# Pairwise waits for the gathers of a graph aggregation, and expert lists built inside the expert rounds with two threshold bits per round

## The diff under test

In the aggregation the limit of three gathers in flight goes. Instead, GpSimd waits in front of every group with an odd number until both gathers of the group in front of it have landed, and doesn't wait for a landing in front of an even group. A group's two gathers count on one semaphore, so SyncE waits once per group.

In layer 0's experts the threshold search handles two bits per round: three candidates are compared and counted at once, in 15 rounds. The loads of the first two experts' weights are issued at the start of the choice. The lists of three experts are built in front of the rounds; each of the other 13 is built inside a round, by VectorE between its other work and by TensorE in the middle of the second product.

```diff
-IN_FLIGHT = 3
...
-        gathered = [[sem(f"gathered{r}_{j}") for j in range(J)] for r in range(SLOTS)]
+        gathered = [sem(f"gathered{r}") for r in range(SLOTS)]
...
                     r = g % SLOTS
                     if g >= SLOTS:
                         pool.wait_ge(slot_free, g - SLOTS + 1)
+                    if g % 2 == 1:
+                        pool.wait_ge(gathered[(g - 1) % SLOTS], (g - 1) // SLOTS * (16 * J) + 16 * J)
                     for j in range(J):
                         n = g * J + j
-                        if n >= IN_FLIGHT:
-                            f, i = divmod(n - IN_FLIGHT, J)
-                            pool.wait_ge(gathered[f % SLOTS][i], (f // SLOTS + 1) * 16)
                         pool.indirect_dma_start(zg[:, r, j, :], None, k.z_rows[:, :],
-                                                bass.IndirectOffsetOnAxis(k.src_groups[:, n:n + 1], 0)).then_inc(gathered[r][j], 16)
+                                                bass.IndirectOffsetOnAxis(k.src_groups[:, n:n + 1], 0)).then_inc(gathered[r], 16)
 
...
                 for g in range(NGR):
-                    for j in range(J):
-                        sp.wait_ge(gathered[g % SLOTS][j], (g // SLOTS + 1) * 16)
+                    sp.wait_ge(gathered[g % SLOTS], (g // SLOTS + 1) * (16 * J))
                     sp.sem_inc(group_ready, 1)
                     if AHEAD <= g < AHEAD + NGR - SLOTS:
                         free(g - AHEAD)
...
-        at_least = sb("at_least", [P, E0, NT], F32)
-        count = sb("count", [P, E0], F32)
-        flag = sb("flag", [P, E0], F32)
+        at_least = sb("at_least", [P, 3, E0, NT], F32)
+        count = sb("count", [P, 3, E0], F32)
+        flag = sb("flag", [P, 3, E0], F32)
+        digit = sb("digit", [P, E0], F32)
+        step_bits = sb("step_bits", [P, 15, 3], I32)
...
         with nc.Block() as block:
+            @block.sync
+            def _(sp):
+                w1, w2, b1, b2 = k.chosen_weights
+                sp.dma_start(b1[:, :, :], I["L0_ffn_b1T"]).then_inc(k.b_loaded, 16)
+                for u in range(2):
+                    sp.dma_start(w1[:, u, :, :], I["L0_ffn_w1"].rearrange("e (c p) n -> e p c n", p=P)[u]).then_inc(k.w_loaded[u], 16)
+                    sp.dma_start(w2[:, u, :, :], I["L0_ffn_w2"].rearrange("e (c p) n -> e p c n", p=P)[u]).then_inc(k.w_loaded[u], 16)
+                    sp.dma_start(b2[:, u, :], I["L0_ffn_b2"][u].partition_broadcast(P)).then_inc(k.w_loaded[u], 16)
+
...
-                per = 6
-                with dve.Fori(0, 30) as b:
+                pairs = k.bits[:, :].rearrange("p (r b) -> p r b", b=2)
+                v.tensor_copy(step_bits[:, :, 0], pairs[:, :, 1])
+                v.tensor_copy(step_bits[:, :, 1], pairs[:, :, 0])
+                chain(v.tensor_tensor(step_bits[:, :, 2], pairs[:, :, 0], pairs[:, :, 1], ALU.bitwise_or))
+
+                per = 7
+                with dve.Fori(0, 15) as b:
                     chain.enter(b, per)
-                    bit = k.bits[:, bass.ds(b, 1)].to_broadcast([P, E0])
-                    chain(v.tensor_tensor(cand[:, :], thr[:, :], bit, ALU.bitwise_or))
-                    chain(v.tensor_tensor(at_least[:, :, :], aff[:, :, :], bcast_last(cand[:, :].bitcast(F32), NT), ALU.is_ge))
-                    chain(v.tensor_reduce(count[:, :], at_least[:, :, :], AX, ALU.add))
+                    bits = step_bits[:, bass.ds(b, 1), :].rearrange("p a d -> p (a d)")
+                    low = step_bits[:, bass.ds(b, 1), 0:1].rearrange("p a d -> p (a d)").to_broadcast([P, E0])
+                    chain(v.tensor_tensor(cand[:, :, :], thr[:, :].unsqueeze(1).to_broadcast([P, 3, E0]), bcast_last(bits, E0), ALU.bitwise_or))
+                    chain(v.tensor_tensor(at_least[:, :, :, :], aff[:, :, :].unsqueeze(1).to_broadcast([P, 3, E0, NT]),
+                                          bcast_last(cand[:, :, :].bitcast(F32), NT), ALU.is_ge))
+                    chain(v.tensor_reduce(count[:, :, :], at_least[:, :, :, :], AX, ALU.add))
                     dve.sem_inc(to_pe, 1)
...
-                    chain(v.tensor_scalar(flag[:, :], k.ps[0][:, 0:E0], float(CAP), None, ALU.is_ge))
-                    chain(v.tensor_tensor(bit_set[:, :], flag[:, :], bit, ALU.mult))
+                    chain(v.tensor_scalar(flag[:, :, :], k.ps[0][:, 0:3 * E0].rearrange("p (d e) -> p d e", d=3), float(CAP), None, ALU.is_ge))
+                    chain(v.tensor_reduce(digit[:, :], flag[:, :, :].rearrange("p d e -> p e d"), AX, ALU.add))
+                    chain(v.tensor_tensor(bit_set[:, :], digit[:, :], low, ALU.mult))
                     chain(v.tensor_tensor(thr[:, :], thr[:, :], bit_set[:, :], ALU.bitwise_or))
-                chain.leave(30)
+                chain.leave(15)
...
-        with nc.Block() as block:
-            @block.vector
-            def _(dve):
-                v = nc.vector
-                dve.sem_inc(list_summed, 2)
-                with dve.Fori(0, E0 // 2) as i:
-                    for u in range(2):
-                        dve.wait_ge(list_summed, i * 2 + (u + 1))
-                        at = place[:, :, :].rearrange("p e t -> p (e t)")[:, bass.ds((i * 2 + u) * NT, NT)]
-                        v.tensor_tensor(placed[:, u], bcast_last(at, PQ), k.iota_bf[:, 0:PQ].unsqueeze(1).to_broadcast([P, NT, PQ]),
-                                        ALU.is_equal).then_inc(placed_ready, 1)
-
...
-                with sp.Fori(0, ER) as i:
+                with sp.Fori(0, ER - 1) as i:
                     for u in range(U):
 
                         sp.wait_ge(y_ready, i * (U * Q0) + (u * Q0 + Q0))
-                        e = i * U + u
+                        e = i * U + (u + U)
                         sp.dma_start(w1[:, u, :, :], I["L0_ffn_w1"].rearrange("e (c p) n -> e p c n", p=P)[e]).then_inc(w_loaded[u], 16)
                         sp.dma_start(w2[:, u, :, :], I["L0_ffn_w2"].rearrange("e (c p) n -> e p c n", p=P)[e]).then_inc(w_loaded[u], 16)
-                        sp.wait_ge(y_done, i * (U * Q0) + (u * Q0 + Q0))
+                        sp.wait_ge(y_done, i * (U * Q0) + (u * Q0 + Q0 + U * Q0))
                         sp.dma_start(b2[:, u, :], I["L0_ffn_b2"][e].partition_broadcast(P)).then_inc(w_loaded[u], 16)
...
-                def body(i, last):
+
+                def place_list(n, b):
+                    at = k.place[:, :, :].rearrange("p e t -> p (e t)")[:, bass.ds(n * NT, NT)]
+                    v.tensor_tensor(placed[:, b], bcast_last(at, PQ), k.iota_bf[:, 0:PQ].unsqueeze(1).to_broadcast([P, NT, PQ]),
+                                    ALU.is_equal).then_inc(placed_ready, 1)
+
+                def read_list(n, b):
+                    dve.wait_ge(list_copied, n + 1)
+                    at = bass.ds(n * Q0, Q0)
+                    v.tensor_tensor(part[:, 1, :], listed[:, b, :, 4], listed[:, b, :, 3], ALU.add)
+                    chain(v.scalar_tensor_tensor(part[:, 0, :], listed[:, b, :, 1], float(P), listed[:, b, :, 0], ALU.mult, ALU.add))
+                    v.tensor_tensor(gates[:, at], part[:, 1, :], listed[:, b, :, 2], ALU.add)
+                    chain(v.tensor_copy(tokens[:, at], part[:, 0, :]))
+
+                def body(i, lists, last):
                     for u in range(U):
                         e = i * U + u
+                        if u < lists:
+                            dve.wait_ge(list_summed, e + (AHEAD0 - 1))
+                            place_list(e + AHEAD0, (u + AHEAD0) % 2)
                         dve.wait_ge(added_all, i * U + (u + 1))
                         v.tensor_copy(add_tok[:, u, :], tokens[:, bass.ds(e * Q0, Q0)]).then_inc(add_tok_ready, 1)
                         dve.wait_ge(w_loaded[u], i * 48 + 48)
                         for q in range(Q0):
-                            dve.wait_ge(y_ready, i * (U * Q0) + (u * Q0 + q + 1 + U * Q0))
+                            dve.wait_ge(y_ready, i * (U * Q0) + (u * Q0 + q + 1))
                             if q == 0 and not last:
                                 v.tensor_copy(gather_tok[:, u, :], tokens[:, bass.ds(e * Q0 + U * Q0, Q0)]).then_inc(gather_tok_ready, 1)
                             chain(v.tensor_tensor(y[:, u, q, :], k.ps[4 + q][0:PQ, :], b2[0:PQ, u, :], ALU.add))
                             v.tensor_scalar(y[:, u, q, :], y[:, u, q, :], gate_col(e, q), None, ALU.mult).then_inc(y_done, 1)
-                with dve.Fori(0, ER - 1) as i:
-                    chain.enter(i, U * Q0)
-                    body(i, False)
-                chain.leave(ER - 1)
-                body(ER - 1, True)
+                        if u < lists:
+                            read_list(e + AHEAD0, AHEAD0 + u)
+
+                dve.sem_inc(added_all, U)
+                dve.sem_inc(y_done, U * Q0)
+                place_list(0, 0)
+                place_list(1, 1)
+                read_list(0, 0)
```

(149 more changed lines are left out.)

## What the kernel has to compute

```python
# graph attention, both layers: 60000 gathered rows, summed by destination
alpha = ex / denom[dst]
msg = alpha[:, :, None] * z[src]
out = jax.ops.segment_sum(msg, dst, num_segments=N)
...
# layer 0 experts (16): each expert chooses its k best tokens
affinity = softmax(x @ gate_weight).transpose(0, 2, 1)
gating, index = jax.lax.top_k(affinity, k)          # k = 468 here
x_in = jnp.take_along_axis(x[:, None, :, :], index[..., None], axis=2)
h = gelu(x_in @ w1[e] + b1[e])
x_e = h @ w2[e] + b2[e]
out = out.at[index].add(gating[..., None] * x_e)
```

## Baseline

| what | value |
|---|---|
| median of 3 runs | 3991.73 us (3988.21 to 4001.29) |
| the profiled execution, and its span | 3983.49 us, 3981.8 us |
| mean granted TensorE clock | 0.872 |
| engines' busy share of the span | PE 73%, DVE 60%, POOL 40%, ACT 23% |
| gathers of both aggregations, GpSimd | 940, 890.6 us busy, 745.4 us idle in front of them |
| middle of an aggregation, 700 to 900 us | PE 156.28 us busy, DVE 142.00, POOL 129.76; clock 1.00; DMA share 0.64, 181 GB/s |
| threshold search, 30 rounds | first operation starts at 1486.22 us, that of the last round at 1582.45 us |
| list building, 1600 to 1712 us | PE 63.78 us busy, DVE 85.81; clock 0.50; DMA share 0.10 |
| middle of the expert rounds, 1800 to 2000 us | PE 200.00 us busy, DVE 36.12, ACT 34.65, POOL 73.96; clock 1.00 |

### Profiler output for the unedited kernel

How to read it: one execution, slowest core, us unless ns; L and a number is a source line. 1 busy time by engine, 2 the same in 40 slices (tenths; PEclk the granted TensorE clock), 3 DMA queues, 4 the chain that set the end, 5 groups by cost and what they waited for, 6 DMA issues and landing times. The chain is left out here.

```text
span 3981.8 us, 56555 instructions
## 1 busy us (share of the span) xinstructions
PE 2925.0 (73%) x12336; PEld 1944.0 (49%) x12337; DVE 2375.1 (60%) x4106; ACT 932.9 (23%) x2417; POOL 1575.2 (40%) x1595
## 2 busy tenths in 40 slices
PE   5968657777776872689997697837877787438990
PEld 2434346666664541544443343425666666336660
DVE  5777777676776865911111503486777776984444
ACT  2100023333334640011111210003333333421210
POOL 0676046666661000023332166406666665002216
PEclk9988779999998875589998898869999999559995
DMA  4326246666662210055654526306666665143337
GB/s 148 88 85 107 80 121 179 179 183 177 183 180 80 76 67 0 0 153 145 156 158 88 150 84 137 99 14 176 181 185 179 180 180 168 58 148 111 124 108 241
DMA packets 330649, 513.26 MB, mean 129 GB/s; under 512 B 172484, under 2 KB 177860, under 8 KB 329744
## 3 DMA queue, kind: packets, MB, share of 16 engines
q0 software_dynamic: 113824, 311.79, 29.3%
q1 hardware_dynamic: 92720, 194.54, 14.2%
q10 hardware_dynamic: 123840, 3.94, 1.8%
HBM read 423.20 MB, written 86.92 MB: 128 GB/s over the span
## 5 line engine op out<-in xcount | busy, mean ns | idle before, releaser
L898 POOL DMA_INDIRECT aggregate_zg<-z_rows,src_groups x940 | 890.6, 947 | 745.4 <-SPq L906 273.8
L932 DVE TENSOR_TENSOR aggregate_msg<-aggregate_zg,bank 128x1024 f32<-128x1024 f32 x528 | 643.4, 1219 | 401.1 <-SPq L911 399.5
L965 PE MATMUL bank<-aggregate_msg,aggregate_onehot 128*128 128x260 f32 x2816 | 720.8, 400 | 203.9 <-DVE aggregate_msg L932 169.2
L965 PEld LDWEIGHTS bank<-aggregate_msg,aggregate_onehot 128*128 128x128 f32 x2816 | 514.0, 192 | 293.8 <-issue 227.8
L862 ACT COPY acc<-bank x530 | 313.9, 592 | 790.3 <-PE bank L952 787.7
L369 POOL DMA_INDIRECT front_d<-src_scores,src_chunks x320 | 315.1, 985 | 262.3 <-DMA src_scores<-s_src 91.2
L1619 POOL DMA_INDIRECT exp_xg<-hn_rows,exp_gather_tok x64 | 66.6, 1041 | 648.1 <-DVE exp_gather_tok L1643 484.0
L965 PE MATMUL bank<-aggregate_msg,s_src 128*128 128x260 f32 x704 | 201.8, 409 | 96.6 <-DVE aggregate_msg L932 92.0
L666 PE MATMUL bank<-front_w,front_table 128*120 128x512 bf16 x960 | 249.5, 399 | 20.2 <-DVE front_w L545 20.2
L927 DVE TENSOR_SCALAR aggregate_onehot<-bank,step_base,dst_groups 128x128 f32<-128x128 f32 x704 | 254.6, 403 | 2.6 <-PEq L957 1.9
L1710 PE MATMUL bank<-exp_w,exp_h_t 128*117 128x512 f32 x512 | 222.5, 592 | 0.7 <-ACT exp_h_t L1677 0.7
(11 more groups left out here) (373 smaller groups left out, 4443.6 us busy)
## 6 DMA issues: line engine op xcount, KB each, us to landing
exp_w<-in_L_ffn_w SPq DMA_DIRECT2D x32, 1024.0 KB
slot_out<-exp_y SPq DMA_DIRECT2D x66, 256.0 KB
z_rows<-front_z SPq DMA_DIRECT2D x60, 256.0 KB, 2.0
hn_rows<-fin_xn SPq DMA_DIRECT2D x20, 768.0 KB, 3.5
aggregate_zg<-z_rows,src_groups POOLq DMA_INDIRECT x940, 3.7
front_early<-src_key SPq DMA_DIRECT2D x16, 640.0 KB, 3.9
front_early<-src_tile SPq DMA_DIRECT2D x16, 640.0 KB, 4.0
front_edge<-src_key SPq DMA_DIRECT2D x16, 640.0 KB, 4.0
```

What stands on the lines that cost most here:

```text
L898: pool.indirect_dma_start(zg[:, r, j, :], None, k.z_rows[:, :], bass.IndirectOffsetOnAxis(k.src_groups[:, n:n + 1], 0)).then_inc(gathered[ ...
L932: v.tensor_tensor(msg[:, m, :, 0:HD].rearrange("p u (h d) -> p u h d", d=DH), z, bcast_last(scale[n % COEF].rearrange("p (u h) -> p u h", ...
L965: nc.tensor.matmul(k.banks[:, bank(t, half), 0:HW].rearrange("p a n -> p (a n)"), lanes_of(n % OS, j), msg[:, m, j * 2 + half, :], start=F ...
```

## On the chip

Run time went up by 12.2%.

| | before | after |
|---|---|---|
| median | 3989.94 us | 4478.63 us |
| ratio, 95% interval | | 1.1222 [1.1205, 1.124] |
| span of the profiled execution | 3981.8 us | 4478.0 us |
| start of the first aggregation's gathers | 529.8 us | 535.2 us |
| first aggregation, first to last gather | 686.0 us | 959.1 us |

The parts add up to the two spans: +5.4 + 273.1 - 60.2 + 278.8 - 0.9 = +496.2 us. The two aggregations lost 552 us, the choice of tokens and the expert rounds gave back 60.

A forecast was written before the change was run, and what follows sets the result against it. GpSimd's gather supply, emptied once per two pairs, was taken to bound the aggregations: 3992 + 450 for both layers - 54 for the choice and experts = 4388 us, range 4285 to 4510.

The forecast's parts named there:

- a cycle is the issue of four gathers and one latency: Aggregation: 3 x 1.25 + about 4.0 = 7.75 us for two pairs, so 911 us per layer, +225, both layers +450.
- the latency with its wake-up: Aggregation, wait for the fourth gather: about 4.0 us; at 3.6 us the kernel takes 4290, at 4.5 us 4500 or more.
- in flight at all times: Aggregation before the change: three gathers are kept in flight without a break, at 2.92 us per pair.
- the eight slots don't help: Aggregation: slots can't hide the stops, as supply is slower than 2.92 us per pair; otherwise 3938 us (faster: 0.05).
- the fear of a lower clock: Aggregation: the clock might fall in TensorE's longer gaps, and the kernel then take 4500 us or more.
- The choice and the experts: Choice of tokens and expert rounds: -14 from the threshold rounds, some 70 us earlier start, +30 for lists; together -54 us.
- The search rounds: Choice of tokens: 15 threshold rounds of about 5.7 us instead of 30 of 3.3 us, 99 becomes 85, -14 us.
- The first expert product: Start of the experts: 3 lists instead of 16 ahead and weights already there, so some 70 us earlier, besides the rounds' -14.
- the lists inside the rounds: Expert rounds: 13 lists where TensorE is never idle, about 2.3 us each at full clock, +30 us.

## Review

### Why the prediction was right: a slower aggregation, by a latency that was read too small

The measured outcome is +489 us (3989.9 to 4478.6, ratio 1.1222 [1.1205, 1.124]). Its main cause is the wait in front of every odd group: GpSimd issues four gathers in 3 x 1.25 us and then stands until the fourth has landed, so that nothing is in flight when it goes on. The cycle measured 8.19 us in the mean for two groups, where a limit of three gathers in flight gave 5.84 us; so the aggregations are 959 and 963 us long instead of 686 and 684. The dependence was measured with only the spacing of the emptying waits varied. The constant, 4.37 us, is one wait of the changed kernel; the rows of two and of eight gathers were worked out before those kernels ran. The number of emptyings is 235 groups over the groups per burst; the waits themselves are 234, 117 and 58:

| gathers per emptying of the queue | emptyings per stage | worked out with 4.37 us | measured, first stage |
|---|---|---|---|
| 2 | 235 | 1321 us | 1321.7 us |
| 4 (the change) | 117.5 | 954 us | 959.1 us |
| 8 | 58.75 | 771 us | 774.7 us |
| never | 0 | 586 us | 587.8 us |

**The step "a cycle is the issue of four gathers and one latency".** Right. The one constant, 4.37 us, fits all three burst lengths within 1%.

**The term that was mis-sized: the latency with its wake-up, taken as 4.0 us.** Over the 117 emptying waits of the first aggregation it measured 4.40 us in the median and 4.43 in the mean, from the issue of the last gather to the start of the next. The 4.0 came from the first wait of the kernel before (3.9 us, from a gather issued at 531.07 to one started at 534.97), one instance at the start; after the change, too, the first wait was the shortest, 3.80 us. More waits stood in the same trace: in its first aggregation 177 of 233 first gathers of a group had to wait, for the third gather in front, and the median from that one's issue was 4.40 us. With 4.40 a cycle is 8.15 us and a stage 958, the aggregations come out at +543 instead of +450, and the kernel at 3992 + 543 - 54 = 4481; measured 4479. The mean over all gathers, 3 x 686 / 470 = 4.38 us, comes as near, but by luck: it mixes 4.51 us for the first gathers of the groups with 4.28 for the second ones, of which 206 of 233 didn't wait at all. Three were the most in flight before, and not in flight at all times, as the prediction had it: that gather had often landed when the next one was issued.

**The step "the eight slots don't help".** Right. A stock can't form when the supply is slower than the consumers can be: VectorE waited 413 us for landed groups in 560 to 1400 us, and with no landing wait at all the same consumers kept up with a stage of 587.8 us. With half of TensorE's products left out in the aggregation, the clock at 0.54 instead of 0.89, the kernel took 4489 us, so TensorE set nothing, and the fear of a lower clock was right as a fact (1.00 to 0.89) and wrong as a cost.

**Whether the pairs themselves cost.** With each group waiting for the group two in front of it, also in pairs and with up to four in flight, the kernel took 3925.3 us, the same as with the old waits (3923.0). What costs is a wait for the newest transfer, which leaves nothing in flight.

**The choice and the experts, forecast -54 us.** With this half of the change alone the kernel took 3923.0 us against 3983.2, so -60. The search rounds came as forecast: 15 of 5.69 us, 85 us instead of 99. The first expert product came 83 us sooner after the start of the choice (forecast 84). From that product to the second aggregation it took 19 us more, where the lists inside the rounds were forecast to cost 30: TensorE, which is never idle there, spent 22.9 us on 13 lists, 1.8 us each and not 2.3. Where the 4 us between 22.9 and 19 went was not looked into.

**The landing alone isn't the price.** The median landing was 3.4 to 3.7 us in these kernels, counted from the start of the gather's instruction. In 87 of the 117 waits of the change the trace has the last gather's landing: 3.67 us after its start in the median, and the next gather starts 0.74 us behind the landing. The page "DMA: Bandwidth & Descriptors" of the Trainium skill, section "Anatomy of one DMA — SWDGE (gpsimd) path", puts one such transfer at a fixed 2.0 us, most of it the wait until the last byte is confirmed, and its bytes over 436 GB/s; for 256 KB that is an estimate of 2.6 us. These gathers took about 1 us longer to land, so here the measurement decides; which part of a gather the 1 us is, no run here shows.

### What to carry to other kernels

Write a limit on transfers as a distance, so that the wait is for a transfer issued some steps ago and others stay in flight; a wait on the newest one costs its whole latency less the issue step that would have stood there anyway. Here that is 117 x (4.43 - 1.25) = 372 us, and the stage took 959.1 us with these waits and 587.8 without. Before a limit is kept at all, try the stage without it: with slots alone both aggregations came to the issuing engine's own pace, and the kernel took 3727.9 us beside 4006.3 for the kernel before, 278 less, with one execution of each. The two stages account for 194 of these 278 us and the choice and the experts for 60; the other 24 weren't looked into. And take a latency under load from many waits in the steady state, and only from instructions that really waited, rather than from the first wait that can be found.

### What the runs showed of the hardware

Three things that I had not expected.

A gather's release hardly depended on how many went with it. With two, four and eight in a burst the mean time from the last issue to the next was 4.39, 4.43 and 4.48 us (the last: (774.7 - 411 x 1.253) / 58), and the rate rose to 211 GB/s with no landing wait, against 181 with at most three in flight, at an unchanged median landing of 3.7 us.

TensorE's granted clock was lower after some of its gaps. After 4.99 us without work, eight products took 3.83 us, at a granted clock of 0.50 (801.2 to 805 us), the lower level; later in the same burst eight took 2.00 us, at 1.00 (807.6 to 810 us), the upper one. After 2.74 us without work, earlier in the stage, eight took 2.02 us, at 1.00 as well (timeline after the change):
```profile
555.41 2.02 PE L962 MATMUL bank<-aggregate_msg,aggregate_onehot 128*128 128x260 f32 x8 [2.74 <-DVE aggregate_msg L929]
...
801.21 3.83 PE L962 MATMUL bank<-aggregate_msg,aggregate_onehot 128*128 128x260 f32 x8 [4.99 <-DVE aggregate_msg L929]
...
807.69 2.00 PE L962 MATMUL bank<-aggregate_msg,aggregate_onehot 128*128 128x260 f32 x8
```
It cost nothing here: with half of the products left out and the clock at 0.54 the stage took 960.2 us, against 959.1.

GpSimd stood still behind a VectorE instruction with two inputs in SBUF. A scatter-add takes it 1.58 us; the one that started inside the placing operation of a list took 5.14 and ended behind it. Timeline after the change, expert rounds:
```profile
1948.63 3.81 DVE L1609 TENSOR_TENSOR exp_placed<-exp_place,iota_bf 128x3510 bf16<-128x3510 bf16 x1
...
1948.80 5.14 POOL L1592 DMA_INDIRECT x_rows<-exp_y,exp_add_tok  x1 [8.04 <-DVE exp_y L1634]
...
1954.25 1.60 POOL L1592 DMA_INDIRECT x_rows<-exp_y,exp_add_tok  x1 [0.30 <-issue]
```
VectorE is done at 1952.44, GpSimd at 1953.94, 1.5 us later: it seems to have done its whole work only then. The first gather of the experts (3.68 us instead of 0.99) shows the same. Beside VectorE's multiplication in the aggregation, which has one of its inputs in PSUM, no gather was held: they took 941 to 959 ns. The Trainium skill, "SBUF — State Buffer", section "Who interferes with whom", says that a VectorE instruction with two SBUF inputs contends with a GpSimd instruction that reads SBUF, and its section "Summary: rules for kernel authors" that the second one to issue is blocked until the first has finished; this trace agrees. The mean scatter rose from 1589 to 2140 ns, off the critical path here.
